# Decoder layer on eight cores: weight comparisons, cross keys and values, ternary passes and instruction orders rearranged

## What was changed

- GpSimd no longer compares weights. ScalarE writes sign(w) and then, in place, |w| with its sum; VectorE computes (|w| >= thr) * sign in two halves per weight matrix. Each matrix has its own mean and threshold.
- The cross keys of block 0 and the cross values are computed between the retention steps, in other accumulator banks.
- The last softmax reciprocal is a VectorE `reciprocal` instead of logarithm and exponential on ScalarE.
- The sum of variance and epsilon for the norms that GpSimd finishes moves to VectorE, and the GELU low parts of quarters 0 and 1 of block 0 move to GpSimd.
- The orders of all four engines change.

```diff
+        mean_bank = [big[:, 3, 0, 0:1], row_bank[:, 0, 0:1]]
+        key_bank = [banks[0][0], big[:, 1, :, :]]
...
             def variances(n):
...
-                done(eng, "gp", n)
+                if n == 0:
+                    done(eng, "kx_sb", 0)
+                else:
+                    done(eng, "vx_sb", 0)
...
             def ctx_keys(n):
                 done(eng, "cTl", n)
-                tile_done(eng, "rm", 1, 1)
+                if n == 0:
+                    done(eng, "gp", 0)
+                else:
+                    tile_done(eng, "rm", 1, 1)
...
-            ret_values(0)
+            ret_values(0, 0)
+            ret_values(0, 1)
+            ctx_keys(0)
             ret_scores(1)
+            ctx_values()
+            ret_values(1, 0)
             variances(0)
-            ret_values(1)
-            ctx_keys(0)
+            ret_values(1, 1)
+            ctx_keys(1)
+            weight_means(0)
             variances(1)
-            ctx_keys(1)
-            ctx_values()
-            weight_means()
             ret_out(0)
             value_spread()
+            ret_out(1)
             x1_transposes(0)
-            ret_out(1)
             cross_queries(0)
             cross_scores(0, 0)
-            x1_transposes(1)
             shift_transposes(0, 0, 0)
             shift_transposes(0, 0, 1)
-            cross_queries(1)
+            x1_transposes(1)
             cross_scores(0, 1)
             shift_transposes(0, 0, 2)
             shift_transposes(0, 0, 3)
+            cross_queries(1)
...
+            weight_means(1)
             cross_scores(1, 0)
...
# ScalarE
+            def weight_signs(k):
                 raw, o = ((w1_raw, w1q), (w2_raw, w2q))[k]
                 landed(eng, ("w1_in", "w2_in")[k])
+                eng.activation(o[:, :, :].rearrange("p a b -> p (a b)"), raw, ACT.Sign).then_inc(S["w_sign"], 1)
+
+            def weight_sizes(k):
+                raw = (w1_raw, w2_raw)[k]
+                eng.wait_ge(S["w_sign"], k + 1)
+                eng.activation(raw, raw, ACT.Abs, accum_out=abs_sum[:, k:k + 1]).then_inc(S["w_abs"], 1)
...
-            weight_sizes(0)
             input_high("cT", 0)
             input_high("cT", 1)
-            weight_sizes(1)
+            weight_signs(0)
             squares(0)
             eng.preload_act_table_set("natural_log_exp_and_others")
+            cross_keys(0)
+            cross_values()
+            weight_sizes(0)
             head_logs(0)
             head_rstd(0)
             squares(1)
-            cross_keys(0)
+            cross_keys(1)
             head_logs(1)
             head_rstd(1)
-            cross_keys(1)
-            cross_values()
+            cross_values_spread()
             norm_rstd(0, 1)
             high_part("x1T", 0)
-            cross_values_spread()
             cross_queries(0)
             norm_rstd(1, 1)
-            high_part("x1T", 1)
+            weight_signs(1)
             exponent(0, 0, 0)
             exponent(0, 0, 1)
-            cross_queries(1)
+            high_part("x1T", 1)
             exponent(0, 0, 2)
             exponent(0, 0, 3)
+            weight_sizes(1)
+            cross_queries(1)
...
-            weight_logs(1, 1)
-            weight_inverses(1, 1)
             eng.preload_act_table_set("gelu_and_others")
...
# VectorE
+            def ternary(k, half):
...
+                done(eng, "w_thr", k)
+                eng.scalar_tensor_tensor(out=o[:, part], in0=raw[:, part], scalar=thr[:, k:k + 1], in1=o[:, part],
+                                         op0=ALU.is_ge, op1=ALU.mult).then_inc(S[f"w_quant{k + 1}"], 1)
+
+            def last_inverse():
+                tile_done(eng, "pv", 1, 1)
+                eng.reciprocal(oT[1][:, 1, :, :], mix_bank[:, 1, :].rearrange("p (c s) -> p c s", c=KC))\
+                   .then_inc(S["rd"], 1)
...
             norm_moments(1, 1, 1)
-            ternary(0)
             norm_apply(1, 1, 0)
             norm_apply(1, 1, 1)
             softmax_max(0, 0, 0)
             softmax_shift(0, 0, 0)
             softmax_max(0, 0, 1)
+            softmax_shift(0, 0, 1)
             low_part("x1T", 1)
-            softmax_shift(0, 0, 1)
+            ternary(0, 0)
             softmax_max(0, 1, 0)
             softmax_shift(0, 1, 0)
             softmax_max(0, 1, 1)
             softmax_shift(0, 1, 1)
+            ternary(0, 1)
             normalize(0, 0)
+            thresholds(1)
...
-            ternary(1)
+            ternary(1, 0)
+            ternary(1, 1)
+            last_inverse()
             normalize(1, 1)
...
-            gelu_low(0)
+            norm_eps(1, 2)
+            gelu_low(2)
             norm_apply(1, 2, 0)
             norm_apply(1, 2, 1)
-            gelu_low(1)
-            gelu_low(2)
             gelu_low(3)
             low_part("x2T", 1)
...
# GpSimd
-            at_least(0)
             plus_bias(0, 1)
             plus_bias(1, 1)
-            at_least(1)
+            gelu_low(0)
+            gelu_low(1)
             norm_rstd(1, 2)
```

More of the change, by code:

```diff
@@ L134, in build @@
         thr = sb("thr", [P, 2])
-        below = sb("below", [P, 2])
         attn_eps = sb("attn_eps", [P, 1])
@@ L191, in build @@
         turn_bank, mix_bank, row_bank = banks[0], banks[1][1], banks[1][0]
+        mean_bank = [big[:, 3, 0, 0:1], row_bank[:, 0, 0:1]]
+        key_bank = [banks[0][0], big[:, 1, :, :]]
         names = """ident_in x0_in x1_in xT0_in xT1_in qw_in kw_in xpos_in small_in v_in g_in decay_in c0_in c1_in mean_in xq_in
             kv_in pick_in wo_in gn_in ones_in wfc_in b1_in w1_in w2_in bias_in centre_in x_store
-            w_hi w_lo w_glo w_late w_zero x_zero w_gn w_abs w_abs_all w_thr w_top w_quant1 w_quant2 vc wv_hi wv_lo
+            w_hi w_lo w_glo w_late w_zero x_zero w_gn w_abs w_abs_all w_thr w_sign w_quant1 w_quant2 vc wv_hi wv_lo
             xTh xTl q k q_swap k_swap q_terms k_terms q_rot k_rot q_par g th gp v v_par r rm av sqd yg gate_wd gate_bd
@@ L199, in build @@
             xs xm xd xt xp pv ln rd od o2 a2 st2 ag2 ep2 po2 x2d x2b x2T x2Th x2Tl
-            f h hh hs hh1 hs1 fo a3 st3 ag3 ep3 po3 y3d""".split()
+            f h hh hs hs_late hh1 hs1 fo a3 st3 ag3 ep3 po3 y3d""".split()
         S = {n: sem(n) for n in names}
@@ L346, in ret_scores, with ret_values @@
                 mm.then_inc(S["r"], 1)
-            def ret_values(n):
+            def ret_values(n, t):
                 done(eng, "v_par", n)
[L351 to L363, removed]
+                tile_done(eng, "rm", n, t)
+                for c in range(KC):
+                    for b in range(2):
+                        for par in range(2):
+                            for r in range(4):
+                                at = (2 * c + par) * SEQ
+                                mm = eng.matmul(
+                                    banks[n][1][32 * r:32 * r + 32, c, t * P + b * SEQ:t * P + (b + 1) * SEQ],
+                                    v_par[n][:, par, b, t, c * P + 32 * r:c * P + 32 * r + 32],
+                                    rT[n][:, r, t, at:at + SEQ], start=(par == 0), stop=(par == 1),
+                                    tile_position=(0, 32 * r))
+                if t == TP - 1:
+                    mm.then_inc(S["av"], 1)
             def variances(n):
@@ L374, in ctx_keys @@
                 done(eng, "cTl", n)
-                tile_done(eng, "rm", 1, 1)
+                if n == 0:
+                    done(eng, "gp", 0)
+                else:
+                    tile_done(eng, "rm", 1, 1)
                 eng.wait_ge(S["w_late"], 2)
-                project(WXK, cT_hi[n], cT_lo[n], big[:, n, :, :], "kx_ps")
+                project(WXK, cT_hi[n], cT_lo[n], key_bank[n], "kx_ps")
             def ctx_values():
                 landed(eng, "kv_in")
-                tile_done(eng, "rm", 1, 1)
+                done(eng, "gp", 1)
                 for n in range(NB):
@@ L387, in ctx_values, with weight_means @@
                         at = (n * TP + t) * XG * XD
-                        mm = split_product(big[:, 2, 0, at:at + XG * XD],
+                        mm = split_product(row_bank[:, 0, at:at + XG * XD],
                                            [(cT_in[n][:, kc, toks], kv_raw[:, 1, kc, :]) for kc in range(KC)])
                 mm.then_inc(S["vx_ps"], 1)
-            def weight_means():
+            def weight_means(k):
                 eng.wait_ge(S["w_zero"], 1)
-                eng.wait_ge(S["w_abs"], 2)
-                tile_done(eng, "rm", 1, 1)
-                eng.matmul(big[:, 3, 0, 0:2], all_mean[:, :], abs_sum[:, :], start=True, stop=True)\
+                eng.wait_ge(S["w_abs"], k + 1)
+                if k == 0:
+                    tile_done(eng, "rm", 1, 1)
+                else:
+                    done(eng, "qx", 1)
+                eng.matmul(mean_bank[k], all_mean[:, :], abs_sum[:, k:k + 1], start=True, stop=True)\
                    .then_inc(S["w_abs_all"], 1)
@@ L403, in value_spread @@
```

(59 more changed lines are left out.)

## What the kernel has to compute

```python
# retention: Q, K, V per head, xpos rotation, decay D, group norm per head, gate
ret = einsum('bnsd,bntd->bnst', Q, K) * D[None]
Y = einsum('bnst,bntv->bnsv', ret, V)
x = layernorm(x + (silu(X @ W_G) * (groupnorm(Y) * gn_weight + gn_bias)) @ W_O)
# cross attention on ctx (64 x 64 x 256), head dim 8, 4 query heads share one key head
attn = softmax(einsum('bhqd,bhkd->bhqk', q @ Wq.T, ctx @ Wk.T) / sqrt(8))
x = layernorm(x + (attn @ (ctx @ Wv.T)) @ Wfc.T + bfc)
# feed-forward, 256 -> 1024 -> 256, ternary weights
def absmean_quant(w):
    scale = mean(abs(w))
    return sign(w) * (abs(w) >= scale * 0.7)
x = layernorm(x + gelu(x @ absmean_quant(w1).T + b1) @ absmean_quant(w2).T + b2)
```

## Where the time went without the edit

| what | value |
|---|---|
| time, median of 3 | 125.21 us (125.04 to 126.6) |
| the profiled execution | 125.51 us, span of its slowest core 123.6 us |
| TensorE busy | 90.5 us, 73% |
| VectorE busy | 80.7 us, 65% |
| ScalarE busy | 55.9 us, 45% |
| GpSimd busy | 44.3 us, 36% |
| mean granted TensorE clock, this core | 0.883 |
| chain that ended last | TensorE 56%, VectorE 23%, issue 9%, DMA 4%, ScalarE 3%, GpSimd 2% |

### Profiler output for the unedited kernel

One profiled execution on the slowest core, in us unless ns is written; L12 is line 12 of the kernel. 1 busy time (PEld: TensorE's weight loads), 2 busy tenths in 40 slices (PEclk: granted clock), 3 DMA queues, 4 the chain that ended last, 5 costly groups with the idle time before them and its releaser, 6 DMA issues.

```text
span 123.6 us, 3097 instructions; the slowest of 8 cores (119.7 to 123.6 us)
## 1 busy us (share of the span) xinstructions
PE 90.5 (73%) x1314; PEld 78.3 (63%) x1314; DVE 80.7 (65%) x126; ACT 55.9 (45%) x106; POOL 44.3 (36%) x42
## 2 busy tenths in 40 slices
PE   0089999962999970694399797997699823999910
PEld 0089997861498940682296666686699613999910
DVE  4857799643742089469970969699580169377681
ACT  4342259899226960353131353535433991119100
POOL 8401623999500099600998000000000059100431
PEclk9999999998559999689756999999779995599997
DMA  2997999970000000000000000000000000000022
GB/s 58 238 307 244 286 363 281 267 194 14 5 0 5 3 3 0 0 0 5 0 0 0 5 0 5 0 5 0 0 5 0 0 0 5 0 0 0 0 85 85
DMA packets 7324, 7.63 MB, mean 62 GB/s; under 512 B 1680, under 2 KB 6416, under 8 KB 7312
## 3 DMA queue, kind: packets, MB, share of 16 engines
q1 hardware_dynamic: 7040, 7.19, 19.5%
q10 hardware_dynamic: 272, 0.26, 0.9%
HBM read 6.92 MB, written 0.52 MB: 60 GB/s over the span
## 4 chain that ended last, share of the span: by engine, by line
PE 56%; DVE 23%; issue 9%; DMA 4%; ACT 3%; POOL 2%; POOLq 1%; DVEq 0%; ACTq 0%
PE pair L288 7%; PE big L288 7%; PE pair L413 6%; PE big L275 6%; PE pair L358 5%; PE pair L531 4%; DMA heads_a<-in_wqk 4%; DVE heads_a L961 4%; DVE e_max L950 4%; PE pair L460 4%; PE big L444 3%; PE pair L270 3%; PE pair L275 3%; PE big L342 2%; DVE bn L931 2%
## 5 line engine op out<-in xcount | busy, mean ns | idle before, releaser
L1131 POOL TENSOR_SCALAR rstd<-bn 128x2 f32<-128x2 f32 x2 | 1.2, 606 | 42.9 <-DVE bn L935 42.9
L950 DVE TENSOR_REDUCE e_max<-big 128x16 f32<-128x1024 f32 x8 | 9.7, 1216 | 5.8 <-PE big L444 5.8
L531 PE MATMUL pair<-w2q,w_lo 128*128 128x256 f32 x32 | 9.9, 334 | 4.7 <-DVE w_lo L986 4.7
L724 ACT ACTIVATE heads_b<-pair 128x512 f32<-128x512 f32 x16 | 8.8, 591 | 7.4 <-PE pair L460 7.4
L460 PE MATMUL pair<-ident,heads_a 128*128 128x128 f32 x64 | 10.4, 315 | 2.0 <-issue 2.0
L460 PEld LDWEIGHTS pair<-ident,heads_a 128*128 128x128 f32 x64 | 8.4, 163 | 4.2 <-issue 4.2
L1170 POOL TENSOR_SCALAR w1q<-w_raw,thr 128x2048 fp32r<-128x2048 f32 x1 | 7.2, 7171 | 10.5 <-DVE below L972 10.5
L531 PEld LDWEIGHTS pair<-w2q,w_lo 128*128 128x128 f32 x32 | 7.3, 227 | 5.6 <-issue 2.8
L961 DVE TENSOR_TENSOR heads_a<-big,e_max 128x1024 f32<-128x1024 f32 x8 | 9.8, 1223 | 0.2
L531 PE MATMUL pair<-w2q,w_hi 128*128 128x256 f32 x32 | 9.2, 314 | 0.0
L606 ACT ACTIVATE T_hi<-pair 128x512 fp32r<-128x512 f32 x4 | 2.4, 597 | 14.4 <-PE pair L270 14.4
(11 more groups left out here) (144 smaller groups left out, 262.4 us busy)
## 6 DMA issues: line engine op xcount, KB each, us to landing
w_raw<-in_w SPq DMA_DIRECT2D x2, 1024.0 KB, 12.5
xT_in<-in_xt SPq DMA_DIRECT2D x2, 256.0 KB, 5.2
decay<-in_c_decay SPq DMA_DIRECT2D x1, 512.0 KB, 8.8
cT_in<-in_ct SPq DMA_DIRECT2D x2, 256.0 KB, 8.1
x_in<-in_x SPq DMA_DIRECT2D x2, 256.0 KB, 9.7
out<-x_b SPq DMA_DIRECT2D x4, 128.0 KB, 1.7
heads_a<-in_wqk ACTq DMA_DIRECT2D x1, 256.0 KB, 5.1
heads_a<-in_wqk SPq DMA_DIRECT2D x1, 256.0 KB, 6.5
```

Source lines behind the costliest of these rows:

```text
L531: mm = eng.matmul(banks[n][t][:, 0, :], a[:, fc, t * P:(t + 1) * P], w2q[:, fc, :], start=(fc == 0 and a is h_lo), stop=(fc == FC - 1 and ...
L724: eng.activation(pT[i % 2][:, r, :, :, :].rearrange("p a b c -> p (a b c)"), turn_bank[r % 2].rearrange("p a b -> p (a b)"), ACT.Exp, scal ...
L950: eng.tensor_reduce(e_max[n][:, heads], score_rows(half), AX.X, ALU.max).then_inc(S["xm"], 1)
```

## On the chip

The kernel now needs 8.0% less time.

The kernel after takes 116.95 us (median of 4, 116.55 to 117.9) against 125.12 us for the kernel before in the same runs (124.18 to 126.6). The ratio of the two kernels is 0.920, with a 95% interval of 0.902 to 0.938; 8.0% of 125 us is 10 us. The ratio is taken only from executions in which neither die of four cores was slowed (of the kernel after these are two further ones, 115.65 and 114.04 us), while all four behind its median of 116.95 us were slowed, so the difference of the medians, 8.2 us, is smaller than the gain. From here on the kernels are compared by their ratios to the kernel before.

What follows compares the result with a forecast made beforehand. Bound: a relay of small steps before the first cross scores, then VectorE's maximum and shift in the softmax stage. Gains of 12.5 us, less 1.2, 1 and about 1, gave net 9.3: 115.9 us, range 112 to 120.5.

Steps and rivals of the forecast that it cites:

- The comparison beside VectorE: Before the first cross scores: without GpSimd's 7.17 us comparison, VectorE's stretched product and mean-and-scale shorten, 2.5 us gained.
- Cross keys and values moved ahead: Ahead of the first output product: they leave that stretch and fill part of an earlier TensorE gap, 2 us net.
- The first ternary pass in halves, away from the normalization: A 2.35 us pass ahead of a normalization becomes halves where VectorE partly waits, 1.5 us gained.
- Cross queries of block 1 behind the second scores: Softmax stage: of 3.79 us of VectorE waiting, 3 us come back; 1.2 us taken back for ternary halves between scores.
- The value spread ahead of the first reciprocal root: On ScalarE: the value spread now stands ahead of the first reciprocal root, 1 us taken back from the gain.
- The tail: End of kernel: first GELU about 4 us earlier, TensorE's 2.35 us low-part wait gone, block 1's transposes sooner, 3.5 us gained.
- A lower clock: TensorE's clock may be granted lower when its work is denser, about 1 us taken back from the gain.

Runs made afterwards that it cites:

- middle orders: Kernel after with ternary halves together, block 0's transposes, block 1's cross queries and ScalarE's order there as in the kernel before: 116.73 us, ratio 0.938.
- old tail: Kernel after with the last reciprocal back on ScalarE as logarithm and exponential, block 0's four GELU low parts back on VectorE: 117.26 us, ratio 0.945.

## Afterwards

### Why the prediction came out right, and which of its terms did not

The forecast was 115.9 us, within 112 to 120.5; 116.95 us was measured, with a ratio of 0.920, or 10 us less than before where 9.3 were forecast. **The main cause of the gain is that waits were taken out of the relays between the engines, in three places of about 3 to 5 us each. The largest is the weight comparison on GpSimd: with nothing changed in the kernel before but this comparison left out, the time fell from 124.29 to 119.43 us, ratio 0.965.** The whole change has 0.920. The sum came out near the measured gain in part by luck, as terms that were too small and terms that brought nothing cancelled.

- *The comparison beside VectorE, 2.5 us.* The mechanism was right, the size too small. On each core the way from the first output product to block 0's transposes is 2.9 us shorter without it: 1.8 on one VectorE product, 1.1 on the normalization. Another 1.8 us lies behind: TensorE waited 4.4 us on each core for those two, and the next output product, 1.89 us at the full clock, took 3.1 to 3.6 us. The sum counted the stretch and not the clock that it cost. With GpSimd's comparison put back into the kernel after (and the signs off ScalarE), the ratio rose from 0.920 to 0.952, about 4.0 us.
- *Cross keys and values moved ahead, 2 us net.* Right in kind, too small: with them put back alone, the way from the end of TensorE's stall at 28 us to the first output product was 12.2 us on the median core instead of 8.3, 3.9 us longer, and the ratio was 0.949, about 3.6 us. In the new place the keys stand ahead of that stall, which on the median core is 0.8 us instead of 2.5, and the values fill the wait for VectorE's decay, so both are nearly free.
- *The first ternary pass in halves, away from the normalization, 1.5 us.* Not found. With both halves put back ahead of the normalization, and the middle orders with them, the way from the output product to the first maximum took 11.6 us instead of 12.0. The pass was read as lying on the path there; the runs show no time that hangs on its place.
- *Cross queries of block 1 behind the second scores, 3 us, less 1.2 us for the halves.* This is the step that failed most. The idle time before the third maximum did go, but the low part and the ternary half came in, with a 0.73 us wait, and from first to last maximum nothing changed: 24.75 us with the old middle orders put back, 24.73 with the new. The prediction read an idle time as gain without placing in it all that had to be done there.
- *The value spread ahead of the first reciprocal root, 1 us given back.* Not measured by itself. It holds ScalarE for 2.16 us there, and with it and the other middle orders put back the way to the first maximum was the 0.4 us shorter that stands above.
- *The tail, 3.5 us.* Nearly right: with it put back alone the first GELU came 4.8 us later, and behind it 1.6 us were regained, 3.2 us net; the ratio was 0.945, about 3.1 us. VectorE's reciprocal takes 1.76 us where logarithm and exponential took 0.80, yet TensorE stands only 0.28 us ahead of the product that needs it.
- *A lower clock, 1 us to be given back.* The sign was wrong. The mean granted clock of the cores rose from 0.90 to 0.95. One wait shows how: with the comparison left out, TensorE's wait of 4.4 us shrank to 1.5, the output product behind it ran at the full clock, and the mean clock rose from 0.90 to 0.92.

The missed gains of the middle orders (1.5 + 3 - 1.2) and the undersized first two terms cancel. The terms as measured, 4.7 + 3.9 + 3.2 us, make 11.8 us, a little more than the median core span fell (10.8 us) and than the ratio gives (10 us). Each of the three parts, put back alone, cost the median core 2.7 to 4.0 us.

What no term had is the spread between the cores. In the profiled execution of the kernel after two cores of eight stand 2.6 and 2.9 us in a stall at 28 us, until a 16 KiB packet of instructions has come, and then run at half clock for several microseconds; these two end last. When the load of the second weight matrix was held back in the kernel after, the stall was gone on all cores but for 0.14 us on one, and the kernel took 111.85 us, ratio 0.898.

What stays open: the old middle orders raised the median core span by 1.5 us without a stretch that shows it, and the ratio by 0.018 within its interval, and why was not tried; the low parts on GpSimd and the reciprocal on VectorE were only undone together.

### What to carry to other kernels

Price a VectorE instruction that another engine stretches together with the wait of TensorE behind it: once that wait is long the clock can go too, here 1.8 us on top of 2.9. Before an idle time is counted as gain, list what the new order puts into it. And in a program on eight cores look at the spread of the spans: a change is worth what it does to the slowest core, and what single cores suffer can be worth as much as a term of the sum: here one load issued later was worth about 2.7 us by the ratio.

### What the runs showed of the hardware

- **GpSimd holds VectorE up in parts of its instruction.** In the kernel before, beside one comparison of 7.17 us, the 128x512 product took 2.46 us, the sum behind it, also of two SBUF inputs, 0.69, and the normalization after that 1.86 for two instead of 0.73, on every core. The Trainium skill, in "SBUF — State Buffer", section "Who interferes with whom", says that a VectorE instruction with two SBUF inputs contends with a GpSimd instruction that reads SBUF, and that whichever comes first holds the shared ports for its whole length. The trace agrees with the first half. It differs on the second: the sum ran unhindered in the middle of the comparison.
- **TensorE can run out of instructions while inputs stream in.** The stall has no releaser and stands at one place of the program: after 46 of the 64 score matmuls on all eight cores before, after 33 of them once the 12 matmuls of the cross keys stood ahead, and after 46 again with the cross keys put back. It lasted 1.8 to 3.0 us before and 0.2 to 2.9 after. On each of these cores it ended 1.2 to 1.5 us after a packet of the queue of the kind "instruction" had ended, and with 1 MB of input held back that packet started at 23.5 to 25.7 us instead of 25.3 to 28.4 and the stall was gone. That this queue is TensorE's own is read from the match, and why two cores got the packet 2 us later than the others is open. The Trainium skill, in "Runtime: NRT & Kernel Launch", section "Instruction fetch mechanics", says that each sequencer fetches its program in blocks through a DMA queue of its own and that this is mostly hidden. The fixed place and the packets of 16 KiB agree with blocks; hidden it was not here, at 0.2 to 3.0 us.
- **A wait of TensorE can cost twice, and one of the same length need not.** After 2.88 us of stall the granted clock was 0.50 from 34 to 38 us, that is 1.2 GHz, and a stretch of 8.29 us took 11.42. In the kernel after with its old tail, cores 0 and 6 both stood 1.80 us; on core 0 the clock was 0.58 in the four microseconds from 30 us and the stretch took 11.43, on core 6 it stayed at 1.00 and the stretch took 8.27. The resume on core 0, then on core 6:
```profile
29.25 0.69 PE L343 MATMUL big<-q_par,heads_b 32*64 32x128 f32 x31 [1.80 <-issue]
29.88 3.02 PE L276 MATMUL pair<-x,cT_in 128*128 128x64 f32 x16
```
```profile
30.08 0.69 PE L343 MATMUL big<-q_par,heads_b 32*64 32x128 f32 x31 [1.80 <-issue]
30.70 2.00 PE L276 MATMUL pair<-x,cT_in 128*128 128x64 f32 x16
```
